# The gates' product on two halves of the array's columns, and a load moved ahead of the moves

### What is the reference?

```python
Q = (x @ W_q + b_q).reshape(B, N, H, hd)
K = (x @ W_k + b_k).reshape(B, N, H, hd)
V = (x @ W_v + b_v).reshape(B, N, H, hd)
scores = jnp.einsum('bihd,bjhd->bhij', Q, K) / jnp.sqrt(jnp.float32(hd))
a = x @ w_g[:D]
c = x @ w_g[D:]
soul_bias = a[:, :, None] + c[:, None, :] + b_g
scores = scores + (soul_bias + jnp.log(adjacency + EPS))[:, None, :, :]
attn = jax.nn.softmax(scores, axis=-1)
out = jnp.einsum('bhij,bjhd->bihd', attn, V).reshape(B, N, D)
return out + x
```

### What was edited?

The gates' product is cut into two products of 256 columns, written to PSUM partitions 0 to 63 and 64 to 127 of the bank, in its first 256 columns. ScalarE reads the two parts in four instructions and puts them side by side, so the rows that are moved later stay as they were; the gates' bias is loaded to a second partition for the lower part. In SyncE's queue, the load of the second half for the logarithm goes ahead of the moves for heads 4 to 7, and these now wait until the last score has been read and no longer only until it has been written.

```diff
-        bg = sb("bg", [64, 1])
+        bg = sb("bg", [P, 1])
...
-                       (bg[0:1, :], b_g.rearrange("(a b) -> a b", a=1))]
+                       (bg[0:1, :], b_g.rearrange("(a b) -> a b", a=1)),
+                       (bg[64:65, :], b_g.rearrange("(a b) -> a b", a=1))]
...
-                ring.wait_filled(sp, b, ("score", NU - 1))
+                ring.wait_emptied(sp, b, ("score", NU - 1))
+                load_log_adj(1, following)
                 queries(ring, b, a, 1)
                 gate_terms(a, 1)
                 keys(a, 1)
-                ring.wait_emptied(sp, b, ("score", NU - 1))
-                load_log_adj(1, following)
                 store(b, into)
...
-                nc.scalar.activation(ac_f32[:], bank_b(ring, ("ac",))[0:64, :], ACT.Identity, bias=bg[:])
-                nc.scalar.activation(ac_hi, bank_b(ring, ("ac",))[0:64, :], ACT.Identity,
-                                     bias=bg[:]).then_inc(ring.emptied["act"], 1)
+                for n in range(2):
+                    part, columns = slice(64 * n, 64 * n + 64), slice(n * N // 2, (n + 1) * N // 2)
+                    bank = bank_b(ring, ("ac",))[part, 0:N // 2]
+                    nc.scalar.activation(ac_f32[:, columns], bank, ACT.Identity, bias=bg[part, :])
+                    ins = nc.scalar.activation(ac_hi[:, columns], bank, ACT.Identity, bias=bg[part, :])
+                ins.then_inc(ring.emptied["act"], 1)
...
                 for k in range(KT):
-                    mm = nc.tensor.matmul(bank_b(ring, ("ac",))[0:64, :], wg[:, k, :], feat_b[:, k, :],
-                                          start=(k == 0), stop=(k == KT - 1))
+                    for n in range(2):
+                        mm = nc.tensor.matmul(bank_b(ring, ("ac",))[64 * n:64 * n + 64, 0:N // 2], wg[:, k, :],
+                                              feat_b[:, k, n * N // 2:(n + 1) * N // 2],
+                                              start=(k == 0), stop=(k == KT - 1))
```

### What does the profiler show before the change?

The page is one execution under the profiler, slowest core; times in us unless marked ns, Lnnn a source line. Parts: engine busy times, 40 slices in busy tenths (PEclk is TensorE's granted clock), DMA queues, the critical chain, the costliest instruction groups (busy, mean ns, idle before and its releaser), DMA issues.

```text
span 1540.7 us, 32753 instructions
## 1 busy us (share of the span) xinstructions
PE 1420.2 (92%) x9680; PEld 889.0 (58%) x9680; DVE 1065.1 (69%) x3190; ACT 1158.9 (75%) x2336; POOL 218.2 (14%) x192
## 2 busy tenths in 40 slices
PE   3777999999999999999999999999999999999987
PEld 2343756556574665657566575655657465565654
DVE  5865667786767768666876766777676677867544
ACT  2326778787887878788787877878788787877897
POOL 1002011111201111020111101011020111102020
PEclk9999999999999999999999999999999999999999
DMA  6005051240504114050320505133050512404050
GB/s 162 14 1 138 1 132 49 60 119 20 158 0 117 61 37 142 20 135 23 103 75 21 157 3 134 41 83 95 21 158 0 130 49 50 128 20 118 1 139 15
DMA packets 64467, 113.06 MB, mean 73 GB/s; under 512 B 14870, under 2 KB 33174, under 8 KB 64438
## 3 DMA queue, kind: packets, MB, share of 16 engines
q1 hardware_dynamic: 63334, 112.17, 26.8%
q10 hardware_dynamic: 1104, 0.53, 0.2%
HBM read 44.44 MB, written 8.39 MB: 34 GB/s over the span
## 4 chain that ended last, share of the span: by engine, by line
PE 70%; ACT 13%; issue 8%; DVE 6%; SPq 1%; DMA 1%; ACTq 0%; POOL 0%; DVEq 0%; POOLq 0%
PE heads_a L1653 14%; PE ring_b L1737 12%; PE ring_a L1609 7%; PE ring_b L1707 7%; PE ring_b L1729 6%; PE heads_b L1755 5%; PE ring_a L1581 4%; ACT logits L788 4%; PE heads_a L1686 4%; PE ring_a L1561 3%; PE ring_b L1714 2%; PE ring_a L1629 2%; ACT turned L801 2%; DVE t_max L1176 1%; DVE probs_a L1215 1%
## 5 line engine op out<-in xcount | busy, mean ns | idle before, releaser
L1284 DVE CUSTOM_DVE_ANT_0 logits<-ring_b,log_adj 128x512 f32<-128x512 f32 x512 | 344.1, 687 | 107.0 <-issue 75.7
L788 ACT ACTIVATE logits<-logits,row_max 128x512 f32<-128x512 f32 x512 | 366.3, 719 | 36.2 <-DVE row_max L1284 33.8
L801 ACT ACTIVATE turned<-ring_b 128x512 f32<-128x512 f32 x512 | 290.1, 595 | 130.1 <-PE ring_b L1737 129.1
L1215 DVE SCALAR_TENSOR_TENSOR probs_a<-ring_a,fc_cols,exp_adj_t 128x512 f32<-128x512 f32 x480 | 326.9, 744 | 13.7 <-PE ring_a L1629 13.7
L1737 PE MATMUL ring_b<-ident,logits 128*128 128x128 f32 x2048 | 293.0, 275 | 16.7 <-ACT logits L788 11.8
L1737 PEld LDWEIGHTS ring_b<-ident,logits 128*128 128x128 f32 x2048 | 238.3, 141 | 94.4 <-issue 25.1
L1653 PE MATMUL heads_a<-probs_a,v 128*32 128x512 f32 x1024 | 245.8, 600 | 3.7 <-DVE probs_a L1215 1.9
L1653 PE MATMUL heads_a<-probs_a,fc_cols 128*32 128x512 f32 x1024 | 245.7, 600 | 0.0
L1729 PE MATMUL ring_b<-k_stack,q_stack 100*128 100x512 f32 x512 | 231.9, 482 | 3.2 <-ACT turned L801 2.2
L613 POOL TENSOR_TENSOR q_lo<-qk_f,q_hi 128x512 fp32r<-128x512 f32 x32 | 41.1, 1283 | 644.7 <-ACT q_hi L771 644.7
L1653 PEld LDWEIGHTS heads_a<-probs_a,v 128*32 128x32 f32 x1024 | 52.7, 109 | 128.8 <-issue 87.4
(11 more groups left out here) (128 smaller groups left out, 2135.0 us busy)
## 6 DMA issues: line engine op xcount, KB each, us to landing
adj_rows<-in_adj_dram SPq DMA_DIRECT2D x16, 1024.0 KB, 6.8
log_adj<-in_adj_dram SPq DMA_DIRECT2D x32, 512.0 KB, 3.5
q_stack<-q_hi SPq DMA_DIRECT2D x128, 128.0 KB, 2.4
k_stack<-k_hi SPq DMA_DIRECT2D x128, 128.0 KB, 2.4
x_rows<-in_x_dram SPq DMA_DIRECT2D x16, 512.0 KB, 3.7
q_stack<-q_lo SPq DMA_DIRECT2D x64, 128.0 KB, 2.7
k_stack<-k_lo SPq DMA_DIRECT2D x64, 128.0 KB, 2.4
x_kept<-x SPq DMA_DIRECT2D x16, 512.0 KB, 4.3
```

The costliest lines, as they stand in the source:

```text
L788: nc.scalar.activation(tile, tile, ACT.Exp, bias=row_max[:, it, h:h + 1], scale=-1.0, accum_out=row_sum[:, it, h:h + 1]).then_inc(probs_b_ ...
L801: nc.scalar.activation(turned[:, n % TURNED, :, t * P:(t + 1) * P], bank_b(ring, ("turned", u)).rearrange("p (j i) -> p j i", i=P), ACT.Co ...
L1215: nc.vector.scalar_tensor_tensor(probs_a[:, (p + 1) % 2, k, jt, :], bank_a(ring, ("g", h)), fc_cols[:, 0, jt, 32 + h:33 + h], turned_exp[: ...
L1284: nc.vector.tensor_tensor_reduce(logits[:, u % LOG_BUFS, :], bank_b(ring, ("score", u)), log_adj[:, it, :], -1.0, FAR, ALU.add, ALU.min, r ...
```

### What were the times without the change?

| | before |
|---|---|
| time, median of three | 1546.35 us (1544.48 to 1547.04) |
| the profiled execution: time, span | 1542.51 us, 1540.7 us |
| TensorE busy | 1420.2 us (92%) |
| ScalarE busy | 1158.9 us (75%) |
| VectorE busy | 1065.1 us (69%) |
| GpSimd busy | 218.2 us (14%) |
| chain that ended last | PE 70%, ACT 13%, issue 8%, DVE 6% |
| granted TensorE clock | 0.994 |

### What happened to the run time?

The kernel now needs 0.53% less time.

| | before | after |
|---|---|---|
| time, median of five | 1546.83 us (1544.48 to 1549.84) | 1537.31 us (1536.23 to 1538.59) |
| ratio | | 0.9947 (95% interval 0.9934 to 0.9959) |
| the profiled execution: time, span | 1542.51 us, 1540.7 us | 1538.16 us, 1536.4 us |
| TensorE busy | 1420.2 us | 1415.4 us |
| ScalarE busy | 1158.9 us | 1164.5 us |

The kernel became faster by 9.5 us in the medians, and by 8.2 us by the ratio, which is not the quotient of the two medians (0.9938). In the kernel after, line 1653 of before is 1656, 1707 is 1710, 1714 is 1718, 1737 is 1742 and 1755 is 1760.

A forecast was written before the change was run, and what follows sets the result against it. The prediction took TensorE to bound the kernel where the change acts. Of 1.0 us saved per batch, about 0.55 us stays after waiting and later losses, 9 us over 16 batches, giving 1538 us (1532 to 1546).

The forecast's parts named there:

- TensorE bounds the kernel at the gates: In a middle round's chain, the gates' product is its own 1.86 us piece, with TensorE's products directly before and behind.
- 1.0 us less of TensorE per batch: At the gates' product, eight records in four side-by-side pairs take 4 x 0.216 = 0.87 us, 1.0 us less.
- ScalarE's four reads cost 0.3 us more: Emptying the gates' bank in four pieces takes about 1.4 us in place of 1.14 us for two, 0.3 us more.
- TensorE would wait for this bank ahead of unit 21's transposes: Unit 21's transposes reuse the gates' bank; TensorE comes earlier and ScalarE later, so 0.2 to 0.4 us of waiting there.
- As much again would be lost later in the round: Another 0.2 to 0.4 us goes to VectorE's probabilities and the round's border, where the chain runs over ScalarE and VectorE.
- 0.55 us per batch stays: Of the 1.0 us saved per batch at the gates, about 0.55 us remains after the losses, 9 us in all.
- The load ahead of the moves gives at most 1.7 us: The second logarithm load leaves some 10 us earlier, moves about 1 us later; ScalarE's one wait for it was 1.7 us.
- The sum over 16 batches: Over the whole run, 16 us if all of the gates' saving reached the end, 9 us after losses.

### Why was the prediction nearly right, and which of its terms were off?

The time was forecast at 1538 us (1532 to 1546) and measured at 1537.31 us, against 1546.83 us before. The place and the way of the gain were right. That the number came out so close is in part luck, as errors in its terms offset each other.

The main cause of the gain is that two products of 256 columns run side by side on the two halves of TensorE's array. The gates' product, a piece of the chain that ends last, fell from 1.86 to 1.01 us in each round. A kernel with the same eight records on one half of the array kept 1.87 us and took 1546.38 us, ratio 1.0007 (0.9997 to 1.0016). A kernel with the product on both halves and nothing changed in the queue of transfers took 1537.02 us, ratio 0.9944 (0.9928 to 0.9961).

- **TensorE bounds the kernel at the gates: right.** What was saved there reached the next round whole, but for one wait: a middle round went from 91.18 to 90.55 us.
- **1.0 us less of TensorE per batch: mis-sized, 0.85 us.** The prediction set the chain's 1.86 us against a sum of pure streaming, 4 x 0.216 = 0.87 us. The streaming was priced well, but the 1.86 us held 0.14 us of weight load in front, and that stays: 0.14 + 1.72 before, 0.14 + 0.87 after. The products that the 0.216 us was read from have no such load in front; they stand behind products cut into the same column groups, though that this is the reason was not tested by itself.
- **ScalarE's four reads cost 0.3 us more: mis-sized, 0.54 us.** The prediction took 0.36 us, the step from the first read of a 256-wide pair to its second, for all four steps. Within a pair it was right (0.35 and 0.37 us), but from the second read of a pair to what follows it took 0.48 us both times, so the four took 1.68 us. Why that step is longer was not tested.
- **TensorE would wait for this bank ahead of unit 21's transposes, which reuse it, 0.2 to 0.4 us: right.** The records show 0.31 us in each of 14 rounds, and the chain lost 0.21 us. In a kernel with the two reads of before, which leaves out half of the gates' terms, the wait was gone, a middle round took 90.34 us, and the kernel took 1533.64 us.
- **As much again would be lost later in the round, to VectorE and at the border: wrong.** Nothing was. Behind the transposes, the pieces of a middle round's chain, but for three short steps, kept their lead over the kernel before to within 0.03 us, over the border too, where the chain passes over ScalarE and VectorE: these engines came earlier along with TensorE.
- **0.55 us per batch stays: near the measured 0.63 us, but not what its own terms give.** With 1.0 us gained, and 0.2 to 0.4 us lost twice, 0.2 to 0.6 us would stay, 0.4 us in the middle, which makes 6.4 us over 16 batches and a time of 1540 us. The prediction stood near the upper end without a reason. A gain put too high, a loss put in that was not there, and a sum above the middle of its terms together came out close.
- **The load ahead of the moves gives at most 1.7 us: right as a bound, and it gave nothing.** It left 7.5 to 7.8 us earlier, and not 10, and the moves 3.2 us later, and not 1. The kernel with this alone took 1544.75 us, ratio 0.9999 (0.9989 to 1.0009), though ScalarE's single wait for the load went away.
- **The sum over 16 batches: right in size, not in place.** Thirteen middle rounds give 8.2 us. Of the three other products the one profile of each kernel shows no gain: in the final round the profile after needed 83.05 us where before needed 82.13, with a stretch at the lower clock in it (granted clock 0.50 for some 3 us).

The Trainium skill, TensorE: Matmul & The Clock Gate, section Measured speedup vs the span model, has the span of packed products as the duration of one plus some 4 ns for each further tile. With the 0.216 us step put in for the duration, four pairs would by this be an estimate of 0.88 us. The piece without its first weights took 0.87 us, and the second record of a pair began 0.006 to 0.007 us behind the first: this trace agrees.

### What carries over to other kernels?

A product that fills only half of the array's columns can be cut along its moving columns and laid on both halves; what that saved here is half of its streaming time (0.85 of 1.72 us), while the load of its first weights (0.14 us) stayed. Look then at who empties the bank: twice as many reads of half the width cost the reader about half as much time again (1.68 against 1.14 us), and the ring slot that reuses the bank shows it. Lay out the result, if it can be done, so that it is read in as few instructions as before; here that was worth a further 0.2 us per round (of 91), in a kernel that left out half of the gates' terms. A layout that keeps all of them with two reads was not tried.

### What was not expected of the hardware?

- **Stretches at the lower clock moved with the timing.** In the final round, each of the three profiled kernels whose gates ran on both halves had a stretch at 1.2 GHz that the three others did not have: the stretch of time from the last middle product to the final one took 83.05 us in the changed kernel, 83.04 with its queue of transfers as before, and 82.92 with the two reads of before, against 82.13 in the kernel before, 82.12 with the load's new place alone and 82.17 with both products on one half. The saving of the round should have made it shorter; instead it was 0.8 to 0.9 us longer. The slow stretch did not always stand in the same place. In the changed kernel, and with its queue as before, it came behind an idle time of TensorE of 2.6 us. With the two reads it came earlier, behind an idle time of 1.34 us, with a granted clock of 0.63 from 1416.40 to 1421.00 us. Both idle times are in all six profiles. Why the clock fell in some only was not tested.
- **The start differs between profiles.** The first gates' product began at 117.64 us in the profile before, at 120.19 us after, and at 118.91 to 119.21 us in the four experiments. A difference of two profiled spans therefore says less than the length of a middle round, which all six profiles gave to within about 0.03 us of what their edits account for.
